# Query and key weights loaded ahead of the waits, and the first group's probability copies moved ahead of the first relus

**Profiler page.** How to read it: one execution, slowest core, us unless ns; L and a number is a source line. 1 busy time by engine, 2 the same in 40 slices (tenths; PEclk the granted TensorE clock), 3 DMA queues, 4 the chain that set the end, 5 groups by cost and what they waited for, 6 DMA issues and landing times.

```text
span 3714.4 us, 80918 instructions
## 1 busy us (share of the span) xinstructions
PE 3612.8 (97%) x32334; PEld 3366.4 (91%) x32334; DVE 3236.5 (87%) x5405; ACT 2843.2 (77%) x4496; POOL 1040.1 (28%) x1129
## 2 busy tenths in 40 slices
PE   5889999999999999999999999999999999999998
PEld 4779999999999999999999999999999999999975
DVE  6889989989898989989898999989899989987557
ACT  4668878888787878878787878878787878876543
POOL 1333232323232332323232232323222232321004
PEclk7779999999999999999999999999999999999999
DMA  7888888888777887888787887878788887874100
GB/s 187 165 163 170 151 155 161 158 156 162 155 151 157 157 159 154 161 157 160 155 153 156 159 159 153 165 153 163 156 152 158 158 160 152 156 136 90 40 14 6
DMA packets 236214, 541.67 MB, mean 146 GB/s; under 512 B 27840, under 2 KB 89792, under 8 KB 235840
## 3 DMA queue, kind: packets, MB, share of 16 engines
q0 software_dynamic: 151776, 432.06, 64.6%
q1 hardware_dynamic: 84064, 104.44, 9.5%
HBM read 99.15 MB, written 5.24 MB: 28 GB/s over the span
## 4 chain that ended last, share of the span: by engine, by line
PE 43%; ACT 7%; issue 1%; DVE 0%; POOL 0%; POOLq 0%; ACTq 0%; DVEq 0%
PE banks L670 14%; PE banks L705 11%; PE banks L494 10%; ACT probT L890 3%; PE banks L657 3%; ACT prob L879 2%; ACT relu L836 2%; PE banks L624 2%; PE banks L651 2%; PE banks L759 1%; ACT value L900 1%; PE banks L629 0%; PE banks L636 0%; PE banks L678 0%; DVE dist L989 0%
## 5 line engine op out<-in xcount | busy, mean ns | idle before, releaser
L448 POOL DMA_DIRECT2D sums<-relu x1024 | 918.9, 941 | 2321.5 <-DVE relu L1012 1408.2
L890 ACT ACTIVATE probT<-banks 128x512 f32<-128x512 f32 (+1 forms) x2048 | 940.3, 516 | 638.0 <-PE banks L494 637.7
L670 PE MATMUL banks<-ctxT,qk_sb 128*128 128x400 f32 (+1 forms) x6144 | 1251.1, 352 | 0.8 <-issue 0.7
L670 PEld LDWEIGHTS banks<-ctxT,qk_sb 128*128 128x128 f32 x6144 | 1091.7, 189 | 4.5 <-issue 2.3
L494 PE MATMUL banks<-ident,prob 128*128 128x128 f32 (+1 forms) x6848 | 955.6, 279 | 18.1 <-ACT product L864 7.8
L1007 DVE SCALAR_TENSOR_TENSOR sums<-relu,slope,sums 128x1601 f32<-128x1601 f32 x497 | 932.6, 1877 | 0.0
L1240 DVE CUSTOM_DVE_ANT_0 prob<-banks,sums 128x1200 f32<-128x1200 f32 x512 | 719.2, 1405 | 202.8 <-PE banks L670 113.3
L494 PEld LDWEIGHTS banks<-ident,prob 128*128 128x128 f32 (+1 forms) x6848 | 786.8, 142 | 114.5 <-issue 43.9
L879 ACT ACTIVATE prob<-prob,nm 128x1601 f32<-128x1601 f32 x512 | 840.0, 1641 | 45.4 <-DVE nm L1240 42.8
L836 ACT ACTIVATE relu<-dist,neg_knot 128x1601 f32<-128x1601 f32 x512 | 841.1, 1644 | 43.1 <-DVE sums L1007 32.5
L705 PE MATMUL banks<-probT,value 128*64 128x128 f32 (+1 forms) x13312 | 783.6, 274 | 3.1 <-DVE xcur L1197 2.8
(11 more groups left out here) (158 smaller groups left out, 1988.5 us busy)
## 6 DMA issues: line engine op xcount, KB each, us to landing
sums<-relu POOLq DMA_DIRECT2D x512, 400.5 KB, 5.5
sums<-relu POOLq DMA_DIRECT2D x512, 400.0 KB, 4.3
dist<-in_fside SPq DMA_DIRECT2D x16, 1601.0 KB, 9.8
wpair<-products SPq DMA_DIRECT2D x128, 128.0 KB, 2.8
maskb<-in_mask SPq DMA_DIRECT2D x16, 800.5 KB, 7.5
ctxT_in<-in_ctxT SPq DMA_DIRECT2D x16, 800.5 KB, 6.1
wpair<-in_wv SPq DMA_DIRECT2D x128, 64.0 KB, 3.4
wo<-in_wo SPq DMA_DIRECT2D x256, 32.0 KB, 3.0
```

The costliest lines, as they stand in the source:

```text
L448: nc.gpsimd.dma_start(sums[:, parity, BY_DMA, lo:hi], buf[:, lo:hi], accum_op=ALU.add).then_inc(added[i], 16)
L670: last = mat(psum[:, 3 * c + i, 0:z - a], qk_sb[:, parity, qp, k % 2, (k // 2) * P:(k // 2 + 1) * P].bitcast(F32R), ctxT[:, s % 2, cp, a:z ...
L890: last = fun(probT[0:m, (u - 1) % 2, ts[0]:ts[-1] + 1, :], psum[0:m, 4 + g % 2, 0:len(ts) * P].rearrange("p (t q) -> p t q", q=P), ACT.Copy)
```

**Timings so far.**

| what | before |
|---|---|
| median of 3 runs | 3714.69 us (3711.61 to 3716.58) |
| profiled execution | 3716.2 us, span 3714.4 us |
| granted TensorE clock, mean | 0.981 |
| PE busy | 3612.8 us, 97% |
| DVE busy | 3236.5 us, 87% |
| ACT busy | 2843.2 us, 77% |
| PE in the first 8 of 40 slices (tenths) | 5 8 8 9 9 9 9 9 |

**Task.**

```python
x = _layernorm(x + _L0_attn_ref(x, Wqkv, Wo))            # self-attention: 16 heads of 8, causal softmax
# cross-attention: 4 layers x 4 sequences, each:
def _attention(x, src, dist, bias, Wq, Wk, Wv, Wo, Wth, bth, Wto, bto):
    q = jnp.einsum('bfd,dnh->bfnh', x, Wq) * H ** (-0.5)
    k = jnp.einsum('btd,dnh->btnh', src, Wk)
    v = jnp.einsum('btd,dnh->btnh', src, Wv)
    hbias = jax.nn.relu(dist[..., None] @ Wth + bth)     # 32 hidden terms for each (query, context) pair
    qs_bias = (hbias @ Wto + bto)[..., 0]
    w = jax.nn.softmax(jnp.einsum('btnh,bfnh->bnft', k, q) + bias + qs_bias[:, None], axis=-1)
    return jnp.einsum('bfnh,nhd->bfd', jnp.einsum('bnft,btnh->bfnh', w, v), Wo)
...
x = _layernorm(x + _L0_ffn_ref(x, Wg, W1, W2, W3))       # 8 experts of 128 tokens each
```

**Change tried.** Two things move, and nothing is added or taken away. SyncE issues the first two loads of `wqk` (chunks 0 and 1, two rows each, 512 KB in all) right after the first mask load; before, they were issued in the chunk loop, behind SyncE's waits for `nmask_done`, `dist_ld` and `sa_qkv`. ScalarE does the three copies of group 0's turned probabilities directly after the first exponentials; before, they came after the wait for the coefficients, the first two relus and the split of the context.

```diff
             sp.dma_start(maskb[:], d["mask"][0].to_broadcast([P, T])).then_inc(mask_ld, 16)
+
+            def load_wqk(i):
+                sp.dma_start(wqk[:, i % 2], d["wqk"][2 * i:2 * i + 2].rearrange("r p a c -> p r a c")).then_inc(wqk_ld[i % 2], 16)
+
+            for i in range(2):
+                load_wqk(i)
             sp.dma_start(xs[:], x_tiles).then_inc(x_ld, 16)
...
                 if i >= 2:
                     sp.wait_ge(multiplied, i - 1)
-                sp.dma_start(wqk[:, i % 2], d["wqk"][2 * i:2 * i + 2].rearrange("r p a c -> p r a c")).then_inc(wqk_ld[i % 2], 16)
+                    load_wqk(i)
                 if i >= 1:
                     store_products(i - 1)
...
+            def sa_copies(group):
+                flat_pT = pT_sa.rearrange("p a b -> p (a b)")
+                for j in range(3):
+                    act.wait_ge(sa_pT, 3 * group + j + 1)
+                    fun(flat_pT[:, j * 4 * P:(j + 1) * 4 * P], psum[:, 4 + j, :], ACT.Copy).then_inc(sa_pTc, 1)
+
             def sa_batch(b, more):
                 for g in range(SG):
                     group = b * SG + g
-                    flat_pT = pT_sa.rearrange("p a b -> p (a b)")
-                    for j in range(3):
-                        act.wait_ge(sa_pT, 3 * group + j + 1)
-                        fun(flat_pT[:, j * 4 * P:(j + 1) * 4 * P], psum[:, 4 + j, :], ACT.Copy).then_inc(sa_pTc, 1)
+                    if group > 0:
+                        sa_copies(group)
...
             sa_exps(FIRST_BATCH, 0)
+            sa_copies(0)
             act.wait_ge(coef_set, 1)
```

**Effect.** About level: a run takes 0.17% less time than it did.

| | before | changed |
|---|---|---|
| median, 12 runs each on the same chip | 3713.51 us (3708.92 to 3717.95) | 3707.92 us (3703.23 to 3710.30) |
| ratio | | 0.9983, 95% interval 0.9976 to 0.9991 |
| span of the profiled execution | 3714.4 us | 3706.2 us |
| PE / DVE / ACT busy | 3612.8 / 3236.5 / 2843.2 us | 3609.6 / 3236.6 / 2841.0 us |

A forecast was written before the change was run, and what follows sets the result against it. VectorE was taken to pace the rest of the self-attention, and TensorE, 97% busy, to bound the cross-attention. Of 7.10 us of VectorE waits, 6 us were taken as gain: 3714.7 - 6 = 3708.7 us, range 3705 to 3713.

The forecast's parts named there:

- that both parts are needed: First 60 us: TensorE moves on only with weights and copies both early; group 0's outputs then done near 30 us.
- The chain of VectorE: Self-attention: VectorE's own chain still ends at 50.0 us, then its waits of 3.48 and 3.62 us, 7.10 in all, vanish.
- What was given back: Accumulating DMAs: term 3, due near 59 to 60, needs term 1 landed near 62; 1 to 2.5 us may be lost.
- The term that was mis-sized: Whole gain, from VectorE's 7.10 us of waits less what the accumulating DMAs take back: taken as 6 us.
- Carried to the end: Cross-attention, TensorE-bound at 97% busy, should start earlier by the 6 us gain and run as before.
- On the other side: Early 512 KB of weights delay context or first bias table, or alignment costs cross-attention: near 3723 us; slower by over 0.2%: 0.04.

**Why the prediction was right, and where its steps were off.**

The prediction said 3708.7 us, a gain of 6 us with nothing clear beyond 0.2%; measured were 3707.92 us and 5.6 us. The forecast and the direction held; not all steps behind them did. Times called after the mark are counted from VectorE's first masked scores of the second group of heads (near 41 us), up to its residual update at the end of the first of the four sequences. A term is one of the bias terms of the first cross-attention step, which VectorE makes along the self-attention and whose halves are added by accumulating DMAs; terms are counted from 0.

**Main cause: the late weights.** TensorE multiplies the weights ahead of the first group's outputs in its program, so from 38.8 us on it could not compute outputs whose operands it had. The loads were issued at 38.47 us, behind SyncE's waits and behind the loads of the second mask (800.5 KB), the second distance table (1601 KB) and the next inputs, and TensorE started at 47.02 after 21.59 us of idleness. Loading them early, with nothing else changed, shortened the time from the mark to the end of the first sequence from 55.07 to 49.74 us (49.91 with both parts), and the kernel's median from 3710.29 to 3707.74 us. The Trainium skill's page "DMA: Bandwidth & Descriptors", section "Queues, rings and completion order", says that each DMA engine takes its descriptors in ring order. The trace of the kernel before fits that: mask, distance table, inputs and weights landed in the order of their issue, near 41.6, 45.8, 46.2 and 46.9 us, and the weights took 8.4 us from issue to landing, while the next load of weights, issued at 49.32 with less ahead of it, took 4.7 us.

**A step that failed: that both parts are needed.** The prediction held that TensorE moves on only if the weights and the copies come early. It is true that with the weights alone TensorE waits for the copies, to 40.31 us, but that wait costs nothing: the first group's outputs end at 46.8 and VectorE asks for them at 51.38. With the copies alone TensorE waited 21.43 us for the weights as ever, VectorE waited 3.31 and 3.62 us, the first sequence ended 54.65 us after the mark, and the median was 3712.89 beside 3710.29 us (ratio 0.9994 to 1.0012). The copies contribute nothing that these runs can show. The step looked at when TensorE gets free and not at when anyone needs its result.

**The chain of VectorE: as predicted.** The prediction let VectorE come to its own end of term 1 unchanged and then find what it had waited for ready. It ended term 1 at 49.95 us (50.0 forecast), ScalarE's copy of the weights' product began at 44.78 (45.5), and both waits, 3.48 us for the first group's outputs and 3.62 us for the next scores, were gone. A third wait for TensorE was not there either, 1.2 us for the projection of the second sequence, so 8.2 us of waits for TensorE were gone in the first sequence, not 7.1.

**What was given back: right in kind, off in place and size.** Forecast were 1 to 2.5 us, at term 3, for the landing of term 1 near 62 us. That landing came earlier (term 1's second half was issued at 54.66, before at 57.29), and term 3 waited only 0.34 us. The loss fell on terms 4 and 5:

```profile
59.36 1.11 DVE L1023 TENSOR_SCALAR relu<-dist,knot,slope 128x1601 f32<-128x1601 f32 x1 [0.34 <-DMA sums<-relu]
...
66.17 1.11 DVE L1023 TENSOR_SCALAR relu<-dist,knot,slope 128x1601 f32<-128x1601 f32 x1 [1.28 <-DMA sums<-relu]
...
68.78 2.77 PE L511 MATMUL banks<-hT 128*128 128x384 f32 x4
...
72.35 1.12 DVE L1023 TENSOR_SCALAR relu<-dist,knot,slope 128x1601 f32<-128x1601 f32 x1 [3.27 <-DMA sums<-relu]
...
73.75 0.41 DVE L1075 TENSOR_TENSOR probT<-banks,wf 128x256 f32<-128x256 f32 x1
```

That is 4.9 us where the kernel before waited 1.7, so 3.2 us given back, and 8.2 - 3.2 = 5.0 us kept. The longest of these waits hides the third wait for TensorE: the projection (L511) ended at 71.55 us, and without the 3.27 us VectorE would have asked for it at 70.48 instead of 73.75. By that estimate 1.1 us of waiting was covered and not won, the give-back counts for about 2.1 us, inside the forecast, and 7.1 - 2.1 gives the same 5.0 us.

**The term that was mis-sized: 6 us.** Of the 7.1 us of waits the prediction took off 1.1, the low end of the 1 to 2.5 us it named for the give-back. By its own figures, term 3 due at 59 to 60 us and term 1 landed near 62, the loss is 2 to 3 us, which would have left a gain of 4.1 to 5.1. The time to the end of the first sequence fell by 5.0 us on the mean of three profiles each. That the medians came out at 5.6 us, so close to 6, is in part luck, as the medians on two other chips show (further down).

With these DMAs cut to half the columns in both kernels, which leaves half of these additions out, VectorE waited for no landing in the first sequence, but 3.1 us of other waits for TensorE stood in their place, and the distance between the kernels grew only from 5.0 to 6.1 us. The landings are thus not the only limit behind VectorE.

**The clock made the old wait dearer.** In both kernels TensorE came out of its idleness at half clock. The stretches of the kernel before (busy times by engine, then the granted clock, DMA share, GB/s) show it idle, then at work on the outputs that VectorE waited for:

```profile
24.70:47.00 22.30, 0.73 (x5) 0.33 (x4) 21.81 (x41) 9.64 (x22) 0.00 (x0) 0.63 0.39 139
47.00:53.00 6.00, 5.98 (x31) 5.78 (x31) 3.02 (x3) 3.63 (x3) 2.57 (x3) 0.50 0.62 122
```

and those of the changed kernel the same work while the clock was full, the idle stretch behind it, and TensorE's next work at half clock:

```profile
25.30:28.80 3.50, 3.47 (x33) 3.26 (x32) 3.47 (x2) 0.00 (x0) 0.00 (x0) 1.00 0.00 0
28.80:45.40 16.60, 0.00 (x0) 0.00 (x0) 16.14 (x38) 8.67 (x20) 0.00 (x0) 0.57 0.42 156
45.40:51.00 5.60, 5.59 (x22) 5.23 (x23) 5.49 (x11) 3.67 (x4) 2.35 (x2) 0.50 0.63 154
```

The product and the outputs took 6 us at 0.50 (1.2 GHz) and 3.5 us at 1.00 (2.4 GHz), so by estimate 2.5 of the 3.48 us that VectorE waited for them were the price of the lower clock. The prediction did not speak of this, nor did it need to: with the weights alone the same work ran from 40.31 to 46.8 us, at the slow pace, and still nobody waited. The Trainium skill's page "TensorE: Matmul & The Clock Gate", section "Part 1: The HAM clock gate", states that this gate passes one of two rates, 1.2 or 2.4 GHz, and the lower one when the engine is idle; these stretches agree, with 1.00 ahead of the idle time and 0.50 behind it.

**Carried to the end, as predicted, with noise of the same size.** The prediction let the cross-attention start earlier and run as before. The shift survives: in the first profiles ScalarE's split of the second step's context, at the end of the first cross-attention step, came at 441.9 us instead of 447.5. Behind it each step takes 209.0 us in either kernel (656.49 - 447.45 before, 650.91 - 441.87 changed). Single steps are longer, at different places in each execution. The 14 steps took 2925.5 us in the one profile without any longer step (the kernel before with short DMAs), 4.4 us more in the first profile of before and 3.2 us more in that of the changed kernel. Over three chips the medians gained 5.6 us (both parts), 3.7 us (both parts, interval 0.9985 to 1.0002) and 2.6 us (weights alone), so some 4 us is a fairer figure for the gain than the first comparison alone.

On the other side the prediction feared that the 512 KB of weights ahead of the other early loads would delay the context or the first bias table. Nothing of the kind shows behind TensorE's first matmul: ScalarE's split of the context began 28.2 us after it in the first profile of before and 28.1 us in that of the changed kernel (at 35.84 and 35.77 us). But the start itself was later in three of the four profiles with early weights, and the mark lay at 41.9 us on the mean of these four and at 40.8 us on that of the four without. Whether the early loads have a part in that is not shown; if they have, 5.0 us less 1.1 us gives the 4 us of the medians.

**What to carry to other kernels.**

A load whose operands and buffer are free belongs ahead of the issuing engine's waits; find it as a long idle before the first use with a DMA as releaser. Judge the gain not by that idle time (21.59 us here) but by what the pacing engine waits for behind it (7.1 us), and then look for the next limit behind that engine, here the chain of accumulating DMAs, which took 3.2 of 8.2 us back, and TensorE again right behind it. When two parts of a change unblock the same engine, compare for each alone the time at which its result would be ready with the time at which it is needed: one of them may be without effect. And take the gain from a mark close to the change as well as from the time: here the time to the end of the first sequence repeated within 0.5 us in each kind of kernel and gave 5.0 us, while medians of 11 to 12 runs gave 2.6 to 5.6 us.

**What the runs showed of the hardware.**

- The cross-attention steps repeat to 0.1 us (208.9 to 209.1 us), but now and then one is longer by 0.4 to 3.9 us. Beside the one profile without any (2925.5 us for 14 steps) these added 2.2 to 5.6 us in the six profiles with full DMAs, as much as the whole gain. In the three without early weights they added 4.4 to 5.6 us, in the three with them 2.2 to 3.2 us; three profiles each do not tell whether that is chance, and the cause is open.
- The start itself varies: TensorE's first matmul began at 7.67 to 7.79 us in the four profiles without early weights, and at 7.66, 8.47, 9.02 and 9.76 us in the four with them. The early loads were issued at 8.1 to 8.3 us, later than the constants had landed in the others, so they cannot simply have stood in the way; whether they have a part in it stays open. If so, it costs some 1 us of the gain.
- The first cross-attention scores started anywhere from 247.4 to 251.2 us in profiles without early weights though the first sequence ended within 0.5 us, counted from the mark: a point 200 us away is a poor measure of a change of 5 us, and one close to the change a good one. What spreads it is not shown.
